# A macaron block with top-1 experts: rows gathered by token after an on-chip inversion of the permutation, and layer one's results added back by accumulating gathers

## The chip, the core and the metric

The kernel runs on one core of one Trainium2 chip. The metric is the device time of that core for one execution, in microseconds (us): the median of three runs. All times below are in us unless ns is written beside them.

## The reference, cut to what matters

The input is x, 4 sequences of 1024 tokens with 128 features. The block is a macaron: half a feed-forward layer of experts, an attention layer, and half a feed-forward layer again with the same weights.

```python
x = x + 0.5 * ffn(layernorm(x))
x = x + attn(layernorm(x))
x = x + 0.5 * ffn(layernorm(x))

def ffn(xf):                                   # D 128, FF 512, 8 experts
    logits = xf @ Wr.T + br
    expert = argmax(logits, axis=-1)           # one expert for each token
    h = relu(einsum('td,efd->etf', xf, W1) + b1[:, None, :])
    y = einsum('etf,edf->etd', h, W2) + b2[:, None, :]
    return y[expert, arange(tokens)]

def attn(x):                                   # 16 heads of 8, chunks of 128
    q, k, v = silu(x @ Wq), silu(x @ Wk), silu(x @ Wv)
    o = lightning_attention(q, k, v, slopes)   # linear, decaying, with a carried state
    o = layernorm(o) * gamma + beta
    return (o * sigmoid(x @ Wg1 @ Wg2)) @ Wo
```

## The kernel before, in words

The 4096 tokens are 32 tiles of 128 rows: eight steps (a step is 128 positions) of four tiles, one for each sequence. The rows stay in SBUF in `rows`. There are two expert passes ("layer one" and "layer two"; index 0 and 1 in the code) with the attention between them.

**Routing.** Each layer is routed in two groups of steps (`SPLIT`, line 23): 3 and 5 in layer one, 4 and 4 in layer two. VectorE takes statistics (`route_stats`, L707), normalises the rows and chooses each token's expert (`route_choose`, L744), counts them with two bf16 products on TensorE (`route_counts`, L1036) and works out for each token the place of its row in an order sorted by expert (`route_place`, L780; `slot_of`, L791). A group of n tiles has n + 7 slots of 128 places, since every expert's rows begin a new slot; both layers have 46 slots. Each slot belongs to one expert (`route_owners`, L793). A place that no token takes keeps the token number 4096.

**Sorting.** `slots_in` is a buffer in HBM with a row of 144 numbers for each place: the token's 128 features, its number, and the scale and shift of its layer norm. SP first fills it with "no token" (`fill_slots`, L290). GpSimd then scatters the rows of one tile into it with one indirect DMA (`sort_rows`, L375). When all tiles of a group are there, SP loads slot after slot into `ring` (`load_slot`, L309).

**Expert pass.** For each slot (`expert_pass`), VectorE normalises the rows (`normalise_slot`, L817), TensorE transposes them, multiplies with the expert's W1 (`up`, L1062) and W2 (`down`, L1072), ScalarE and VectorE each take half of the relu (L524, L832), and VectorE adds bias and result to the row (`add_b2`, L825; `add_y`, L839). GpSimd scatters the slot's rows by token number (`scatter`, L389), with a memset before each as a pause: in layer one to the buffer `x1` in HBM, in layer two to the output. In layer one, SP loads `x1` back into `rows` when a group's scatters have landed (`load_x1`, L326); attention reads it there.

**Attention** has eight turns, one for each step. In a turn TensorE forms the products, GpSimd the outer products of k and v and a part of the sums (`outer_part`, L277; `half_sum`, L434), VectorE multiplies with q and sums (L869, L878). The statistics and the router products of layer two follow some turns behind. After turn 6 (`ROUTE_TURN`) VectorE and TensorE route the first group of layer two.

**What sets the order.** Each engine has one stream, written out by hand; work is put between other work by dictionaries that name the slot before which it stands (the argument `between` of `expert_pass`, `hooks` of `loads`). The engines wait for each other by semaphores. GpSimd's stream is: both groups' sorts, the scatters of layer one, the turns, the sort of group 2, ten scatters, the sort of group 3, the other scatters.

## Time and profile before

| what | value |
|---|---|
| median of three runs | 468.12 (467.64 to 468.3) |
| own time of the profiled execution | 462.0 |
| its span | 460.2 |
| mean granted clock of TensorE | 0.893 |
| TensorE matmul busy | 362.2 (79%) |
| VectorE busy | 347.2 (75%) |
| GpSimd busy | 312.2 (68%) |
| ScalarE busy | 193.4 (42%) |

The span is the stretch of the profiled execution from its first to its last instruction; shares are shares of it. The granted clock is TensorE's, as a share of full speed. In rows, PE is TensorE's matmul, PEld its weight loads, DVE VectorE, ACT ScalarE, POOL GpSimd, SP the engine that issues most transfers; L and a number is the line of the kernel, and `out<-in` names what is written and read. The group numbers of the code are 0 and 1 for layer one, 2 and 3 for layer two.

### The profile page before, as it was taken

Reading aid. Unit: us, or ns where it says so; the run is one execution under the profiler, and the core shown is the slowest. Engines: PE = TensorE matmul, PEld = TensorE weight load, DVE = VectorE, ACT = ScalarE, POOL = GpSimd, SP = SyncE. Lnnn points to the kernel's source line nnn. Section 1 sums busy time; section 2 is a strip of 40 time slices with the busy share of each in tenths; the row PEclk is TensorE's granted clock in tenths of the full one; section 3 lists DMA queues with packets and bytes.
Section 4 is the critical chain, followed back from the end, with each engine's and each line's share of the span. In section 5 each row is a group of like instructions: output and inputs, shape, how many; then the busy total and the mean of one; then the engine's idle time right before and its main releaser. Section 6 shows DMA issues by size and latency. Waiting matters only on the chain.

```text
span 460.2 us, 10537 instructions
## 1 busy us (share of the span) xinstructions
PE 362.2 (79%) x2474; PEld 320.5 (70%) x2474; DVE 347.2 (75%) x1064; ACT 193.4 (42%) x590; POOL 312.2 (68%) x386
## 2 busy tenths in 40 slices
PE   5684799999989848695969778647478889299993
PEld 2673699999978636474756666535478778299992
DVE  3945477777774896979999998989857877067871
ACT  1181255555546312333463627320365345055550
POOL 1037988888986896848577776857513457887573
PEclk9555599999999997979999999959779999599997
DMA  8991667676861008700000000001164544477740
GB/s 238 304 348 66 196 205 220 189 233 194 250 192 38 18 11 225 183 2 0 2 1 0 1 1 2 0 0 59 63 185 125 150 129 130 131 213 219 211 138 1
DMA packets 54218, 56.08 MB, mean 122 GB/s; under 512 B 6828, under 2 KB 39881, under 8 KB 53904
## 3 DMA queue, kind: packets, MB, share of 16 engines
q1 hardware_dynamic: 48736, 45.85, 35.0%
q0 software_dynamic: 4992, 8.94, 5.4%
q10 hardware_dynamic: 432, 0.63, 0.5%
q8 instruction: 23, 0.38, 0.3%
q14 instruction: 35, 0.29, 0.2%
HBM read 39.69 MB, written 17.53 MB: 124 GB/s over the span
## 4 chain that ended last, share of the span: by engine, by line
PE 25%; POOL 24%; issue 23%; DVE 20%; DMA 4%; POOLq 1%; SPq 1%; ACT 0%; ACTq 0%; DVEq 0%
PE bank L1072 9%; POOL slots_in L385 9%; PE bank L1062 9%; POOL out_x L396 8%; POOL scratch L372 4%; DVE o_in L878 4%; PE bank L1120 3%; DVE st L665 2%; PE bank L1100 2%; PE bank L1154 1%; POOL x L396 1%; DVE tt L689 1%; DMA br_sb<-in_br 1%; DVE o_gT L897 1%; DVE qS L869 1%
## 5 line engine op out<-in xcount | busy, mean ns | idle before, releaser
L1062 PE MATMUL bank<-slot_xT,w_ring 128*128 128x128 f32 x736 | 104.1, 285 | 17.9 <-issue 9.8
L1062 PEld LDWEIGHTS bank<-slot_xT,w_ring 128*128 128x128 f32 x736 | 94.4, 199 | 20.7 <-issue 13.6
L385 POOL DMA_INDIRECT slots_in<-rows,slot_of x64 | 62.1, 970 | 49.1 <-DVE slot_of L791 33.0
L1120 PE MATMUL bank<-outer_all,decay_sb 128*128 128x256 f32 x256 | 70.1, 400 | 11.0 <-POOL outer_all L277 7.9
L832 DVE TENSOR_SCALAR hT_b<-bank,b_cur 128x128 f32<-128x128 f32 x184 | 55.7, 345 | 24.1 <-PE bank L1062 23.8
L372 POOL MEMSET scratch<- 128x512 f32 (+1 forms) x112 | 50.8, 453 | 29.7 <-DVE ring L839 29.0
L524 ACT ACTIVATE hT_a<-bank,b_cur 128x128 f32<-128x128 f32 x184 | 57.5, 364 | 27.3 <-PE bank L1062 26.8
L1120 PEld LDWEIGHTS bank<-outer_all,decay_sb 128*128 128x128 f32 x256 | 48.9, 200 | 28.2 <-POOL outer_all L277 9.0
L277 POOL TENSOR_TENSOR outer_all<-qkv 128x512 f32<-128x512 f32 x60 | 63.1, 1076 | 3.2 <-ACT qkv L562 3.1
L1072 PE MATMUL bank<-w_sb,hT_a 128*128 x368 | 59.6, 285 | 2.5 <-issue 0.6
L1072 PE MATMUL bank<-w_sb,hT_b 128*128 x368 | 56.6, 277 | 0.0
L396 POOL DMA_INDIRECT out_x<-ring x46 | 44.8, 975 | 15.8 <-POOL scratch L372 11.7
L878 DVE TENSOR_REDUCE o_in<-qS 128x64 f32<-128x256 f32 (+1 forms) x64 | 53.6, 857 | 0.0
L1072 PEld LDWEIGHTS bank<-w_sb,hT_a 128*128 128x128 f32 x368 | 49.1, 194 | 6.1 <-issue 5.9
L396 POOL DMA_INDIRECT x<-ring x46 | 45.7, 994 | 7.6 <-POOL scratch L372 5.9
L1072 PEld LDWEIGHTS bank<-w_sb,hT_b 128*128 128x128 f32 x368 | 49.1, 194 | 0.0
L869 DVE TENSOR_TENSOR qS<-bank,qkv 128x512 f32<-128x512 f32 x64 | 43.3, 679 | 6.2 <-PE bank L1120 6.2
L839 DVE SCALAR_TENSOR_TENSOR ring<-bank,ring 128x128 f32<-128x128 f32 x92 | 26.7, 290 | 25.4 <-PE bank L1072 24.6
L517 ACT ACTIVATE b_cur<-b_t 128x4 f32 x92 | 18.8, 205 | 62.6 <-DVE hT_b L832 59.8
L817 DVE TENSOR_SCALAR slot_n<-ring 128x128 f32<-128x128 f32 x92 | 44.0, 480 | 1.4 <-DMA ring<-slots_in 1.2
L434 POOL TENSOR_TENSOR qS<-qS 128x256 f32<-128x256 f32 x28 | 20.4, 727 | 36.2 <-DVE qS L869 36.0
L825 DVE TENSOR_TENSOR ring<-ring,b_sb 128x128 f32<-128x128 f32 x92 | 27.0, 293 | 20.1 <-DVE slot_n L817 11.2
(119 smaller groups left out, 555.8 us busy)
## 6 DMA issues: line engine op xcount, KB each, us to landing
w_ring<-in_w1t SPq DMA_DIRECT2D x92, 256.0 KB
ring<-slots_in SPq DMA_DIRECT2D x92, 72.0 KB
slots_in<-fill SPq DMA_DIRECT2D x2, 1656.0 KB, 12.9
rows<-in_x SPq DMA_DIRECT2D x8, 256.0 KB, 6.5
w_sb<-in_w2t SPq DMA_DIRECT2D x1, 2048.0 KB, 10.6
rows<-x SPq DMA_DIRECT2D x8, 256.0 KB, 4.7
slots_in<-fill SPq DMA_DIRECT2D x1, 1944.0 KB, 14.6
slots_in<-fill SPq DMA_DIRECT2D x1, 1368.0 KB, 8.8
```

The lines of the kernel that those rows point to most:

```text
L277: return eng.tensor_tensor(u_.rearrange("p (h d e) -> p h d e", d=HD, e=HD), k_.rearrange("p (h d) e -> p h d e", d=HD), v_, ALU.mult)
L372: pool.memset(scratch[k % 2][:, 0:columns], 0.0).then_inc(paused, 1)
L385: pool.indirect_dma_start(slots_in[u], bass.IndirectOffsetOnAxis(ap=slot_of[u][:, t:t + 1], axis=0), row_of(unit.first + t), None).then_in ...
L396: pool.indirect_dma_start(x1 if layer_of(G) == 0 else out, bass.IndirectOffsetOnAxis(ap=ids_in_ring(G), axis=0), in_ring(G, 0, D), None, b ...
L524: last = nc.scalar.activation(hT_a[G % 2][:, f * P:(f + 1) * P], bank_a[:, f * P:(f + 1) * P], ACT.Relu, bias=b1_cur[G % 2][:, f:f + 1])
L817: nc.vector.tensor_scalar(slot_n[G % 3][:, :], in_ring(G, 0, D), in_ring(G, SCALE_AT, SCALE_AT + 1), in_ring(G, SHIFT_AT, SHIFT_AT + 1), A ...
L832: last = nc.vector.tensor_scalar(hT_b[G % 2][:, f * P:(f + 1) * P], bank_b[:, f * P:(f + 1) * P], b1_cur[G % 2][:, 2 + f:3 + f], 0.0, ALU. ...
L869: nc.vector.tensor_tensor(qS[h % 4][:, :].rearrange("p (b a e) -> p b a e", b=BATCH, e=HD), bank[h % 3][:, :].rearrange("p (b a e) -> p b ...
L878: nc.vector.tensor_reduce(o_in[:, h * w:(h + 1) * w].rearrange("p (a e) -> p a e", e=HD), qS[h % 4][:, :].rearrange("p (a d e) -> p a e d" ...
L1062: last = mm(to[:, f * P:(f + 1) * P], w1_ring[G % W1_BUFS][:, (2 * half + f) * P:(2 * half + f + 1) * P], slot_xT[G % 2][:, :], start=True ...
L1072: last = mm(y_bank[:, 0:D], h[:, f % 2 * P:(f % 2 + 1) * P], w2_sb[:, bass.ds(expert[G] + f * D, D)], start=(f == 0), stop=(f == FB - 1))
L1120: last = mm(to, decay_sb[:, (2 * h + a) * P:(2 * h + a + 1) * P], u, start=True, stop=True)
```

## The change

Places are no longer sent to HBM by the token; instead each slot fetches its rows by token number.

- **Inversion on chip.** From the place of each token (slot number `slot_hi` and lane in the slot `slot_lo`) VectorE builds two 0/1 tables in bf16: in which slot a token is, times parts of the token's number (`invert_slots`, `invert_ids`), and in which lane (`invert_lanes`). TensorE multiplies the two, tile by tile, and so sums up for each place the number of its token (`invert`); VectorE reads it (`invert_read`) as `token_in` and, in layer two, `token_out`, which is at least 4096 where a place is empty.
- **Gathers.** SP stores the normalised rows of each step to `rows_d` (`store_rows`; in layer two the row and its normalised copy). GpSimd gathers a slot's rows from there straight into `ring` (`gather`). The fills, the sorts, the reloads of slots, the normalising of slots on VectorE, the pauses and the buffer `x1` are gone. `ring` has 28 slots instead of 24.
- **Adding back.** In layer one VectorE writes only 0.5 (y + b2) to `y_sb`; SP stores it (`store_y`), and GpSimd adds it to `rows` by gathers that accumulate (`add_back`, one per tile): three steps in the expert pass, five in turns 0 to 4.
- **Router.** TensorE's router products take the raw rows; VectorE applies scale and shift to the logits (`shift_logits`, `scale_logits`). Layer one's rows are normalised on ScalarE (`normalise_tiles`), the second group's inside the expert pass.
- **Order.** Only group 0 is routed ahead of the expert pass of layer one; group 1 is routed within it, before slots 0 to 15. Layer two's groups become 5 and 3 steps; group 2 is routed behind turn 7. GpSimd's order in layer two is 27 gathers, 17 scatters, 6 gathers, 13 pairs of a scatter and a gather, 16 scatters.

```diff
-SPLIT = ((3, 5), (4, 4))
+SPLIT = ((3, 5), (5, 3))
-ROW = 144
-RING = 24
-LOAD_SEMS = 8
+ROW = 2 * D
+RING = 28
+Y_BUFS = 4
+LOAD_SEMS = 12
...
         @block.sync
-            fill_slots(0)
-            fill_slots(1)
...
+            def store_rows(l, s):
+                u = GROUPS * l + (0 if s < SPLIT[l][0] else 1)
+                at = (s * BATCH - UNIT[u].first) * P
+                sp.wait_ge(rows_kept, l * STEPS + s + 1)
+                sp.dma_start(rows_d[u][at:at + BATCH * P, :].rearrange("(b p) w -> p b w", p=P),
+                             rows_v[:, s * BATCH:(s + 1) * BATCH, (0 if l else D):ROW]).then_inc(rows_stored[u], 16)
+            def store_y(G):
+                sp.wait_ge(y_done, G + 1)
+                if G >= Y_BUFS:
+                    wait_y_stored(sp, G - Y_BUFS)
...
+                sp.dma_start(y_d[u][at:at + P, :], y_sb[G % Y_BUFS][:, :]).then_inc(y_stored[G % Y_BUFS], 16)
...
         @block.gpsimd
+            def gather(first, end):
+                for G in range(first, end):
+                    u = unit_of(G)
+                    if first_of_unit(G):
+                        pool.wait_ge(tokens_known[u], 1)
+                        pool.wait_ge(rows_stored[u], 16 * SPLIT[layer_of(G)][u % GROUPS])
+                    if G >= RING:
+                        pool.wait_ge(xT_ready, G - RING + 1)
+                        if layer_of(G - RING) == 1:
+                            wait_scattered(pool, G - RING - LAYER_TILES)
+                    if G >= LOAD_SEMS:
+                        pool.wait_ge(slot_loaded[G % LOAD_SEMS], nth_load(G - LOAD_SEMS))
+                    j = G - UNIT[u].start
                     pool.indirect_dma_start(
-                        slots_in[u], bass.IndirectOffsetOnAxis(ap=slot_of[u][:, t:t + 1], axis=0),
-                        row_of(unit.first + t), None).then_inc(rows_sorted[u], 16)
+                        n_in_ring(G) if layer_of(G) == 0 else in_ring(G), None,
+                        rows_d[u],
+                        bass.IndirectOffsetOnAxis(ap=token_in[u][:, j:j + 1], axis=0)).then_inc(slot_loaded[G % LOAD_SEMS], 16)
+            def add_back(s):
+                u = 0 if s < SPLIT[0][0] else 1
+                if s in (0, SPLIT[0][0]):
+                    last = UNIT[u].start + UNIT[u].slots
+                    for G in range(last - Y_BUFS, last):
+                        wait_y_stored(pool, G)
+                for b in range(BATCH):
+                    t = s * BATCH + b
+                    pool.indirect_dma_start(
+                        x_of(t), None, y_d[u],
+                        bass.IndirectOffsetOnAxis(ap=slot_of[u][:, t - UNIT[u].first:t - UNIT[u].first + 1], axis=0),
+                        compute_op=ALU.add).then_inc(x1_ready[s], 16)
...
-            sort_rows(0)
-            sort_rows(1)
-            scatter(0, LAYER_TILES - LATE)
+            gather(0, 28)
+            add_back(0)
+            gather(28, 32)
+            add_back(1)
+            gather(32, 36)
+            add_back(2)
+            gather(36, LAYER_TILES)
...
         @block.vector
+            def invert_slots(u):
+                chain, tiles, slots = chains[u], UNIT[u].tiles, UNIT[u].slots
+                pos, hi, lo = slot_of_f[:, 0:tiles], slot_hi[:, 0:tiles], slot_lo[:, 0:tiles]
+                if u < GROUPS:
+                    nc.vector.tensor_copy(slot_of[u][:, :], pos).then_inc(slots_known[u], 1)
+                chain.link(nc.vector.tensor_scalar(hi, pos, 0.5 - P / 2, 1.0 / P, ALU.add, ALU.mult))
+                chain.link(nc.vector.tensor_scalar(hi, hi, ROUND, -ROUND, ALU.add, ALU.add))
+                nc.vector.scalar_tensor_tensor(out=lo, in0=hi, scalar=-float(P), in1=pos, op0=ALU.mult, op1=ALU.add)
+                chain.link(nc.vector.tensor_tensor(
+                    in_slot[:, 0:tiles * slots].rearrange("p (i s) -> p i s", s=slots),
+                    cst("lane")[:, 0:slots].unsqueeze(1).to_broadcast([P, tiles, slots]),
+                    hi.unsqueeze(2).to_broadcast([P, tiles, slots]), ALU.is_equal))
+            def invert_ids(u):
...
+            def invert_lanes(u, first, end):
+                lanes = in_lane[:, first * P:end * P].rearrange("p (i l) -> p i l", l=P)
+                ins = nc.vector.tensor_tensor(lanes, cst("lane").unsqueeze(1).to_broadcast([P, end - first, P]),
+                                              slot_lo[:, first:end].unsqueeze(2).to_broadcast([P, end - first, P]), ALU.is_equal)
+                if end == UNIT[u].tiles:
+                    ins.then_inc(placed_known[u], 1)
+            def invert_read(u):
...
-                normalise_slot(base)
                 for G in range(base - 1, end + 1):
-                    if G + 2 < end:
-                        normalise_slot(G + 2)
                     if G - base in between:
                         between[G - base]()
...
         @block.tensor
+            def invert(u):
+                pe.wait_ge(placed_known[u], 1)
+                tiles, width = UNIT[u].tiles, ways_of(u) * UNIT[u].slots
+                for i in range(tiles):
+                    last = mm(counts_bank[:, PLACED_AT:PLACED_AT + width], in_lane[:, i * P:(i + 1) * P],
+                              in_slot_id[:, i * width:(i + 1) * width], start=(i == 0), stop=(i == tiles - 1))
+                last.then_inc(placed_ready[u], 1)
```

Two places where instructions move. First GpSimd, from its last outer products of attention to the end of the program; `carry` is the attention's state, `scratch` the memset that pauses, `rows_d` the stored rows. Before (the pair of a memset and a scatter is issued ten times ahead of the second sort of 16 and 36 times behind it):

```order
L277 TENSOR_TENSOR outer_all<-qkv 128x512 x7
L412 TENSOR_TENSOR carry_new<-carry_new,const_sb 128x512
L417 TENSOR_TENSOR carry<-carry,carry_new 128x512
L385 DMA slots_in<-rows,slot_of 2944x144 x16
L372 MEMSET scratch 128x256
L396 DMA out_x<-ring 4096x128
```

And with the change (the last two lines are a pair that stands there 13 times; 16 scatters follow):

```order
L295 TENSOR_TENSOR outer_all<-qkv 128x512 x7
L429 TENSOR_TENSOR carry_new<-carry_new,const_sb 128x512
L434 TENSOR_TENSOR carry<-carry,carry_new 128x512
L384 DMA ring<-rows_d,token_in 128x256 x27
L413 DMA out_x<-ring,token_out 4096x128 x17
L384 DMA ring<-rows_d,token_in 128x256 x6
L413 DMA out_x<-ring,token_out 4096x128
L384 DMA ring<-rows_d,token_in 128x256
```

Sixteen scatters into the sorted buffer become 27 gathers, and the second group's 16 become 19 gathers that stand among the scatters of results.

Second VectorE, the routing of group 2, which stands behind turn 6 before and behind turn 7 with the change; `outer_all` is the attention's buffer, in whose space the tables lie. Before:

```order
L732 TENSOR_TENSOR logits<-bank,br_sb 128x32
L754 TENSOR_REDUCE best<-logits 128x16
...
L791 CAST slot_of<-slot_of_f 128x16
L798 TENSOR_TENSOR ended<-ends_e,const_sb 1x184
...
L805 TENSOR_SCALAR owner_ff<-owner_f 1x23
L665 BN_STATS st<-o_all 128x6 x4
```

And with the change:

```order
L832 TENSOR_REDUCE slot_of_f<-outer_all 128x20
L840 TENSOR_SCALAR slot_hi<-slot_of_f 128x20
L841 TENSOR_SCALAR slot_hi<-slot_hi 128x20
L842 SCALAR_TENSOR_TENSOR slot_lo<-slot_hi,slot_of_f 128x20
L843 TENSOR_TENSOR outer_all<-const_sb,slot_hi 128x540
L855 TENSOR_TENSOR outer_all<-outer_all,const_sb 128x20x27 x2
L857 TENSOR_SCALAR outer_all<-outer_all,const_sb 128x20x27
L861 TENSOR_TENSOR outer_all<-const_sb,slot_lo 128x2560
...
L871 COPY token_f<-bank 128x27
L872 SCALAR_TENSOR_TENSOR token_in<-bank,token_f 128x27
```

Where the places went to GpSimd as integers (L791), they now go through the tables of slots, numbers and lanes and come back from TensorE before GpSimd can use them.

## Rows read from the trace of the kernel before

**Rows 1.** Stages: from:to, length, busy us (xinstr) PE, PEld, DVE, ACT, POOL, PEclk, DMA, GB/s.
```profile
0.00:11.50 11.50, 6.51 (x56) 2.74 (x56) 3.96 (x23) 1.49 (x2) 1.35 (x9) 1.00 0.81 238
11.50:52.10 40.60, 25.08 (x141) 22.90 (x141) 26.47 (x115) 13.58 (x34) 17.86 (x20) 0.53 0.71 225
52.10:153.30 101.20, 98.30 (x799) 94.22 (x800) 72.74 (x253) 53.57 (x193) 88.86 (x116) 0.97 0.64 187
...
217.80:299.40 81.60, 65.33 (x356) 51.54 (x356) 78.93 (x185) 41.33 (x98) 59.36 (x61) 1.00 0.00 1
300.40:310.20 9.80, 4.50 (x16) 3.82 (x17) 8.61 (x26) 1.33 (x5) 4.64 (x5) 0.50 0.00 0
310.20:328.00 17.80, 11.43 (x54) 9.16 (x52) 17.63 (x43) 4.28 (x10) 13.53 (x15) 0.88 0.16 57
390.00:400.00 10.00, 0.18 (x3) 0.07 (x1) 1.07 (x3) 0.43 (x2) 8.43 (x12) 0.63 0.31 93
```

**Rows 2.** Costliest groups: instruction, count | busy us, mean ns | idle before, releaser.
```profile
L385 POOL DMA_INDIRECT slots_in<-rows,slot_of x64 | 62.1, 970 | 49.1 <-DVE slot_of L791 33.0
...
L396 POOL DMA_INDIRECT out_x<-ring x46 | 44.8, 975 | 15.8 <-POOL scratch L372 11.7
...
L869 DVE TENSOR_TENSOR qS<-bank,qkv 128x512 f32<-128x512 f32 x64 | 43.3, 679 | 6.2 <-PE bank L1120 6.2
...
L817 DVE TENSOR_SCALAR slot_n<-ring 128x128 f32<-128x128 f32 x92 | 44.0, 480 | 1.4 <-DMA ring<-slots_in 1.2
```

**Rows 3.** Timeline of GpSimd, first sort: start, us, instruction [idle before <-releaser].
```profile
29.80 1.11 POOL L385 DMA_INDIRECT slots_in<-rows,slot_of  x1 [27.90 <-DVE slot_of L791]
...
43.88 1.01 POOL L385 DMA_INDIRECT slots_in<-rows,slot_of  x1 [0.30 <-issue]
```

**Rows 4.** Timeline of VectorE, routing of group 0.
```profile
10.24 0.18 DVE L677 TENSOR_TENSOR mean<-st 128x12 f32<-128x12 f32 x1
...
23.33 0.25 DVE L754 TENSOR_REDUCE best<-logits 128x12 f32<-128x96 f32 x1
...
28.63 0.17 DVE L791 CAST slot_of<-slot_of_f 128x12 int32<-128x12 f32 x1
```

**Rows 5.** Timeline of TensorE: routing, and first products of slots in both passes.
```profile
28.82 1.09 PE L1026 MATMUL bank<-const_sb,normed 128*128 128x128 f32 x4
...
31.28 1.09 PE L1026 MATMUL bank<-const_sb,normed 128*128 128x128 f32 x4
...
52.07 2.04 PE L1062 MATMUL bank<-slot_xT,w_ring 128*128 128x128 f32 x8 [1.84 <-DMA w_ring<-in_w1t]
...
424.42 1.06 PE L1062 MATMUL bank<-slot_xT,w_ring 128*128 128x128 f32 x8
...
426.32 1.06 PE L1062 MATMUL bank<-slot_xT,w_ring 128*128 128x128 f32 x8
```

**Rows 6.** DMA issues: transfer, queue, count, median us from issue to landing.
```profile
slots_in<-rows,slot_of POOLq DMA_INDIRECT x64, 2.3
```

**Rows 7.** Timeline of VectorE, start of turn 1.
```profile
176.81 0.87 DVE L665 BATCH_NORM_STATS2 st<-rows 128x6 f32<-128x128 f32 x4 [4.93 <-DMA rows<-x]
```

**Rows 8.** Timeline of GpSimd in one attention turn.
```profile
245.13 0.73 POOL L434 TENSOR_TENSOR qS<-qS 128x256 f32<-128x256 f32 x1 [0.90 <-DVE qS L869]
...
248.85 0.73 POOL L434 TENSOR_TENSOR qS<-qS 128x256 f32<-128x256 f32 x1 [1.77 <-DVE qS L869]
```

**Rows 9.** Timeline of GpSimd, around the second sort's end and at the end.
```profile
395.10 0.99 POOL L396 DMA_INDIRECT out_x<-ring  x1 [0.17 <-POOL scratch L372]
396.58 0.98 POOL L396 DMA_INDIRECT out_x<-ring  x1 [0.16 <-POOL scratch L372]
...
453.82 0.97 POOL L396 DMA_INDIRECT out_x<-ring  x1 [0.43 <-issue]
```

**Rows 10.** Timeline of VectorE, start of the second expert pass.
```profile
335.31 0.34 DVE L817 TENSOR_SCALAR slot_n<-ring 128x128 f32<-128x128 f32 x1
```

**Rows 11.** Timeline of GpSimd there, with its idle time ahead of the row.
```profile
342.98 0.31 POOL L372 MEMSET scratch<- 128x256 f32 x1 [12.93 <-DVE ring L839]
```

More of the change, by code:

```diff
@@ L182, in build @@
         owner_fb = sb("owner_fb", [1, LAYER_TILES], I32)
-        slot_of = [sb(f"slot_of{u}", [P, UNIT[u].tiles], I32) for u in range(UNITS)]
+        slot_of = [sb(f"slot_of{u}", [P, UNIT[u].tiles], I32) for u in range(GROUPS)]
+        token_in = [sb(f"token_in{u}", [P, UNIT[u].slots], I32) for u in range(UNITS)]
+        token_out = [sb(f"token_out{u}", [P, UNIT[u].slots], I32) for u in range(GROUPS, UNITS)]
         AHEAD, OUTPUT, ROUTED = 0, BATCH, 2 * BATCH
@@ L349, in _ @@
[L349 to L355 removed]
+                    if layer_of(first) == 0 and first <= G - 2 < end:
+                        store_y(G - 2)
+                    if G - first in hooks:
+                        hooks[G - first]()
@@ L450, in attention @@
                     decay_keys(n)
-                late(1)
                 half_sum(n, 3)
@@ L482, in _ @@
+            scatter(LAYER_TILES, LAYER_TILES + EARLY_RESULTS)
+            gather(UNIT[3].start, UNIT[3].start + GATHERS_FIRST)
+            rest = UNIT[3].slots - GATHERS_FIRST
+            for i in range(rest):
+                G = LAYER_TILES + EARLY_RESULTS + i
+                scatter(G, G + 1)
+                gather(UNIT[3].start + GATHERS_FIRST + i, UNIT[3].start + GATHERS_FIRST + i + 1)
+            scatter(LAYER_TILES + EARLY_RESULTS + rest, LAYERS * LAYER_TILES)
         @block.scalar
@@ L705, in small, with route_stats @@
                 ins.then_inc(chain, 1)
-            def route_stats(g):
-                tiles = UNIT[g].tiles
-                for c in range(SPLIT[0][g]):
+            def route_stats(g, first, end):
+                for c in range(first, end):
                     r = UNIT[g].first // BATCH + c
@@ new lines, in invert_ids @@
+            def invert_ids(u):
+                tiles, slots, first, ways = UNIT[u].tiles, UNIT[u].slots, UNIT[u].first, ways_of(u)
+                hit = in_slot[:, 0:tiles * slots].rearrange("p (i s) -> p i s", s=slots)
+                ids = in_slot_id[:, 0:tiles * ways * slots].rearrange("p (i k s) -> p i k s", k=ways, s=slots)
+                numbers = [cst("lane")[:, 0:tiles], cst("tile_id")[:, first:first + tiles]]
+                for k in range(ways - 1):
+                    nc.vector.tensor_tensor(ids[:, :, k + 1], hit, numbers[k].unsqueeze(2).to_broadcast([P, tiles, slots]),
+                                            ALU.mult)
+                nc.vector.tensor_scalar(ids[:, :, 0], hit, cst("row_id"), None, ALU.mult)
```

467 lines of the change are left out of this document (248 added, 219 removed).

## The prediction, made before the changed kernel had run

> **What bounds the kernel now.** I read the stage table first, then the costliest groups, then the timelines at the seams between stages. The stage table [rows 1] is to show that no engine is full everywhere. Up to 52.1 us nothing but routing happens: TensorE is busy 25 of 40.6 us there at a granted clock of 0.53 (the lower of its two levels, 1.2 GHz), after 1.00 in the first 11.5 us. The layer-one expert pass, 52.1 to 153.3, is TensorE's (98.3 of 101.2 us). The attention turns are VectorE's (78.9 of 81.6 us in four turns, so 20.4 a turn). Then come three holes: 9.8 us of routing between turns 6 and 7, 10 us of nothing on TensorE at 390, and the end.
>
> The groups [rows 2] give GpSimd's price: an indirect DMA occupies it 0.970 to 0.975 us, whether it scatters rows (L385) or results (L396), 576 or 512 bytes a row. Following one another without pauses, twelve of them start from 29.80 to 43.88 [rows 3], that is 1.28 us each (I use 1.27, without the first's slower start). These scatters wait for `slot_of`, which ends VectorE's chain from the first statistics step at 10.24 over choosing an expert (23.33) to the place (28.63) [rows 4]. The layer-one pass then begins at 52.07 [rows 5], 23.4 us after the places are known: twelve scatters, 2.3 us to landing [rows 6], a reload and a weight load. After the pass, turn 1 waits 4.93 us for layer one's results to come back from HBM [rows 7].
>
> **The change, part by part.** All against the profiled execution: span 460.2, own time 462.0. The median of the runs is 468.12, 6.1 us above that, and I carry this distance over.
>
> *Start to the first expert product: -20 us.* Removed: both fills of the slot buffers on SP's queue, twelve scatters, the wait for all of them, normalising before the router product. Added on the path: four logit operations, and the inversion. Statistics end where they do now at the latest (10.24), the norm chain takes 2.8 us as now, copies and logit operations 1.8: choosing begins at 14.8 instead of 23.33. From there to the places 5.3 us, as in [rows 4]. The inversion for 12 tiles and 19 slots has 228 columns four times and 1536 once; L869 does 512 columns in 0.679 us [rows 2], so 1.4 and 2.0 us, with 0.6 for high and low part, some 1.5 for twelve small matmuls (an estimate between the 0.1 and 0.3 us of such bf16 products) and 0.5 to read: 26.1. TensorE may be later: at its low clock one router step takes 2.46 us (28.82 to 31.28) [rows 5], eight of them from 5.5 us end at 25.2, and the inverting matmuls stand behind all of them. I take tokens known at 27.5, one gather and its landing 1.0 + 2.3, transpose and copy 1.2: 32 against 52.07. Bounds: 28.5 (rows landing early, full clock) and 37 (low clock, row stores queued behind the 2 MB of W2 on SP): -23.6 to -15.
>
> *Layer-one pass: +6 us.* The pass loses 46 normalisations (L817, 480 ns) and 46 additions from VectorE, gains a store of each result on SP, and takes group 1's routing and inversion into tiles 0 to 15 and its normalising (two activations a tile) on ScalarE into tiles 0 to 9. A steady tile costs TensorE 1.90 us (424.42 to 426.32) [rows 5]; VectorE has up to 1.3 us more in these tiles, of which about 0.7 is covered by what L817 leaves and the rest is not: 0.4 x 15 = 6. GpSimd generates 46 gathers and 12 adds, 58 x 1.27 = 74 us, less than the pass; but the twelve adds stand between gathers, and tiles 36 on may find theirs 1 to 2 us late. Group 1's gathers wait for the tokens of tile 15 and are needed at tile 19: about 8 us for a 4 us need. Bounds 0 (all covered) and +12 (nothing covered).
>
> *Attention: 0 us.* Gone: the reload and its 4.93 us wait [rows 7]. New: 20 adding gathers on GpSimd in turns 0 to 4, four a turn, 5.1 us. The trace has no accumulating transfer; the nearest rows are the scatters, 0.97 busy and 1.27 apart, and I take that. A turn leaves GpSimd about 5.5 us, (81.6 - 59.4) / 4 [rows 1], in waits such as 0.90 and 1.77 us [rows 8]. The adds stand before the half sum that now waits 0.90, so that half sum, and VectorE's sum behind it, come some 1.3 us later, in four turns: +5.2. Turn 0 swaps six scatters with pauses for four adds: even. Bounds: -5 (all hidden), +10 (1.8 us more in each turn than I take).
>
> *From the end of turn 6 to the end: -4 us.* Now: 9.8 us of routing, then 328.0 to 460.2, which makes 142.0. The groups become 5 and 3 steps, and group 2's routing moves behind turn 7, where nothing covers it: 6.5 us for choice and places of 160 columns, 0.6, then 540 columns four times and 2560 once, 2.8 + 3.4, twenty matmuls and their waits 2, reading 0.5: 16. Then GpSimd has 27 gathers, 17 scatters, 6 gathers, 13 pairs, 16 scatters in a fixed order: 92 indirect DMAs, which I follow at 1.27: 116.8. From the end of the last one to the span's end now is 460.2 - 454.8 = 5.4 [rows 9]. Together 138.2. TensorE is not late there: its 46 tiles, at 2.3 us for the first 27 and 1.9 then, end some 9 us before GpSimd's last scatter, which replaces the hole of 10 us at 390 [rows 1]. Queued behind a late gather would be the scatters, and behind them nothing but the end. Bounds: 1.14 apart (0.97 and the 0.17 that the trace shows before a scatter behind a pause) is -11.5; 1.48 (395.10 to 396.58) [rows 9] is +19. TensorE's own end limits the first to about -9, and idle waits within that order soften neither.
>
> Sum: -20 + 6 + 0 - 4 = **-18 us**, span 442, own time 444, median **450**.
>
> **A rule against it.** The trace shows VectorE's L817 at 480 ns on average [rows 2] and at 340 in a stretch of 12.9 us in which GpSimd is idle [rows 10, 11], while the indirect DMAs keep to 0.97: VectorE pays for the overlap. The Trainium skill ("SBUF — State Buffer", Who interferes with whom) says that whichever starts first holds a shared port for its whole instruction, so that a copy or tensor_scalar on VectorE can keep GpSimd from writing descriptors. Row and rule differ on who waits; by the rule the sum would be -12, by the row -18.
>
> **Rivals.**
> - *Held descriptors.* VectorE's inversion has about fifteen copies, casts and tensor_scalars a group; if each kept GpSimd waiting by 0.4 us, pass two's order of 92 would end 6 us later: 456. Against it: the 0.97 of L385 and L396 in busy and quiet stretches alike.
> - *Dear indirect DMAs: slower.* A gather, or an adding one, may cost GpSimd more than a scatter; nothing in the trace shows either. On the path are 46 gathers after turn 7 and 16 adds in turns 1 to 4: 62 x e. The gain of 18 is gone at e = 0.29, a spacing of 1.56 us; at e = 0.5 it is 468 + 13 = 481.
> - *Adds not hidden.* If GpSimd's four adds lengthen each of five turns by all their 5.1 us, that is +20 on the forecast: 470, just slower.
> - *Covered throughout.* TensorE keeps its full clock through the router steps, the pass hides the routing, the turns hide the adds, and TensorE sets pass two's end: -23.6 + 0 - 5 - 9: 431.
> - *Tokens too late.* The change is to let the pass start before group 1 is routed; if its tokens come only when tile 19 is due, TensorE stands still for 6 to 10 us, as at 390: 458.
>
> **How the numbers follow.** Forecast 0.56 (its own range 440 to 460), covered throughout 0.15, held descriptors 0.08, late tokens 0.03: faster, 0.82. Dear DMAs 0.10, adds not hidden 0.05: slower, 0.15. The 0.03 left is a gain just eaten up; 0.2%, or 0.9 us, is about what a measurement of this kernel can tell from none. The range reaches into the fast case and to the nearer slow one: 434 to 472.
>
> **What would show it.** First product of the layer-one pass at 28 to 37 us instead of 52.07; tiles 0 to 15 of it at 2.2 to 2.6 us, then 1.9; no DMA wait before turn 1, turns 1 to 4 at 21 to 22 us and 5 and 6 at 20.4; 16 us from turn 7 to the first gather; then GpSimd without idle time to the end at 1.27 a DMA, and no hole on TensorE. Wrong it is if a gather or an add shows more than 1.1 us busy, if turns 1 to 4 pass 23 us, or if TensorE waits at tile 19.

## The result: slower by 4 to 5%

The changed kernel takes 485.83 us in the median of ten runs (480.64 to 491.43), the kernel before 466.7 in ten (458.96 to 468.85): a ratio of 1.05, with a 95% interval of 1.0415 to 1.0584. The ratios here and below count only the faster executions of either kernel; the two medians are 4.1% apart. The forecast was 450 with a range to 472. The profiled execution has a span of 485.6 against 460.2, 25.4 us more. The medians differ by 19.1 only: the profiled execution took 487.6 with the change, 1.8 above the median, and 462.0 before, 4.7 below it.

The stage table of the kernel after, cut at the first and the last first-product (a slot's product with W1) of the layer-one pass, at the choice of experts behind turn 7 and at the first gather of layer two (columns as in [rows 1]):

```profile
0.00:33.84 33.84, 26.35 (x177) 24.52 (x177) 20.98 (x100) 11.73 (x26) 4.87 (x10) 1.00 0.69 215
33.84:72.84 39.00, 35.15 (x270) 32.69 (x270) 25.22 (x84) 22.33 (x80) 14.01 (x15) 1.00 0.78 216
72.84:149.53 76.69, 65.04 (x524) 62.32 (x523) 30.70 (x116) 35.32 (x128) 46.40 (x41) 0.96 0.63 156
149.53:344.10 194.57, 144.85 (x669) 116.88 (x667) 160.87 (x358) 70.24 (x152) 137.16 (x127) 0.86 0.10 22
344.10:358.56 14.46, 2.71 (x26) 2.39 (x27) 13.27 (x40) 0.79 (x3) 0.00 (x0) 0.50 0.11 36
358.56:485.60 127.04, 101.24 (x850) 97.19 (x848) 69.14 (x264) 54.58 (x199) 90.46 (x92) 0.92 0.59 169
```

The same cuts in the kernel before lie at 52.07, 147.91 and 328.0, with the 9.8 us of routing between turns 6 and 7 counted to the end there. This gives the balance:

| stage | before | after | difference | forecast |
|---|---|---|---|---|
| start to first expert product | 52.1 | 33.8 | -18.2 | -20 |
| layer-one pass, first to last first-product | 95.8 | 115.7 | +19.9 | +6 |
| attention to the end of turn 7 | 170.3 | 194.6 | +24.3 | 0 |
| routing of group 2 to the end | 142.0 | 141.5 | -0.5 | -4 |

The gain at the start is there. The pass and the turns take it back twice over. Part of the loss of the pass comes early, in the 39.0 us that the second row of the stage table gives for the first 15 tiles; in the kernel before these take 31.43:

```profile
52.07:83.50 31.43, 31.34 (x247) 30.69 (x248) 21.35 (x71) 15.79 (x59) 28.27 (x39) 0.91 0.70 208
```

The costliest groups name the operation that no row of before had shown:

```profile
L384 POOL DMA_INDIRECT ring<-rows_d,token_in x92 | 88.0, 956 | 105.8 <-DVE token_in L872 78.9
...
L398 POOL DMA_INDIRECT rows<-y_d,slot_of x32 | 49.7, 1552 | 11.8 <-issue 8.2
...
L413 POOL DMA_INDIRECT out_x<-ring,token_out x46 | 46.4, 1008 | 14.0 <-issue 12.2
```

A gather (L384) occupies GpSimd as long as a scatter did [rows 2]; the adding gather (L398, an "add" from here on) occupies it 1.55 us. In GpSimd's timeline of the pass, shown next, the four adds of a step start 1.87 apart (87.81 to 93.41):

```profile
28.48 1.12 POOL L384 DMA_INDIRECT ring<-rows_d,token_in  x1 [27.21 <-DVE token_in L872]
...
73.74 0.94 POOL L384 DMA_INDIRECT ring<-rows_d,token_in  x1 [21.62 <-DVE token_in L872]
...
87.81 1.59 POOL L398 DMA_INDIRECT rows<-y_d,slot_of  x1 [3.13 <-DMA y_d<-y_sb]
...
93.41 1.54 POOL L398 DMA_INDIRECT rows<-y_d,slot_of  x1 [0.30 <-issue]
95.25 0.99 POOL L384 DMA_INDIRECT ring<-rows_d,token_in  x1 [0.30 <-issue]
...
107.73 0.99 POOL L384 DMA_INDIRECT ring<-rows_d,token_in  x1 [0.30 <-issue]
```

GpSimd first stands still for 21.6 us until group 1's tokens are known, and then has everything to do at once: the gathers of slots 28, 32 and 36 stand behind four adds each. TensorE transposes a slot's rows (L1182) just ahead of the first product (L1190) of the slot before. Its timeline shows the transposes of slots 28 and 32 waiting for their gathers, and with them the first products of slots 27 and 31, which would come 1.9 us after those of slots 26 and 30:

```profile
94.06 1.06 PE L1190 MATMUL bank<-slot_xT,w_ring 128*128 128x128 f32 x8
...
99.10 0.33 PE L1182 MATMUL bank<-const_sb,ring 128*128 128x128 f32 x1 [3.09 <-DMA ring<-rows_d,token_in]
99.27 1.06 PE L1190 MATMUL bank<-slot_xT,w_ring 128*128 128x128 f32 x8
...
104.96 1.06 PE L1190 MATMUL bank<-slot_xT,w_ring 128*128 128x128 f32 x8
...
112.17 0.47 PE L1182 MATMUL bank<-const_sb,ring 128*128 128x128 f32 x1 [5.25 <-DMA ring<-rows_d,token_in]
112.44 1.92 PE L1190 MATMUL bank<-slot_xT,w_ring 128*128 128x128 f32 x8
```

In a turn the adds stand in one place. GpSimd's timeline of turn 2, and of the start of turn 3, shows that the half sums behind them no longer wait (0.90 and 1.77 in [rows 8]), while waits of 2.77 and 0.75 remain where no add stands:

```profile
204.01 0.73 POOL L451 TENSOR_TENSOR qS<-qS 128x256 f32<-128x256 f32 x1 [2.77 <-DVE qS L954]
204.70 2.10 POOL L295 TENSOR_TENSOR outer_all<-qkv 128x512 f32<-128x512 f32 x2
206.94 1.55 POOL L398 DMA_INDIRECT rows<-y_d,slot_of  x1
...
212.54 1.54 POOL L398 DMA_INDIRECT rows<-y_d,slot_of  x1 [0.30 <-issue]
213.52 1.32 POOL L451 TENSOR_TENSOR qS<-qS 128x256 f32<-128x256 f32 x1
...
221.05 0.72 POOL L451 TENSOR_TENSOR qS<-qS 128x256 f32<-128x256 f32 x1 [0.75 <-DVE qS L954]
```

The stage table by turns (a turn reckoned from one decay of the keys on GpSimd, L422, to the next; here turns 2 and 3, which have adds, and 5 and 6, which have none) shows the price, and that turns without adds are long too, at a granted clock of 0.69 and 0.85:

```profile
188.51:214.19 25.68, 16.77 (x79) 13.21 (x78) 20.88 (x46) 8.21 (x17) 21.03 (x20) 0.93 0.09 11
214.19:239.85 25.66, 18.78 (x82) 14.67 (x82) 20.81 (x46) 9.79 (x22) 20.99 (x21) 0.80 0.15 31
...
265.58:287.66 22.08, 15.94 (x68) 13.59 (x67) 18.67 (x42) 9.22 (x21) 15.34 (x16) 0.69 0.10 28
287.66:310.53 22.87, 19.51 (x92) 16.14 (x91) 19.18 (x45) 10.31 (x23) 14.80 (x16) 0.85 0.07 24
```

The theory from here: the adding gathers' price and place make GpSimd the bound of turns 1 to 4 and of the middle of the pass, where late tokens have crowded its work. Rivals: that the price is one of reading or writing there and not of adding; that the order is at fault and not the price; that TensorE's clock made the turns long.

### The profile page after: what moved, and what is told of

It reads as the page before. It is cut to its first block, busy times and chain, and to the rows that moved or that the text cites. A ratio compares the mean times of both kernels' runs of the same rounds, so it can differ in the third digit from the quotient of the medians.

```text
span 485.6 us, 10238 instructions
## 1 busy us (share of the span) xinstructions
PE 375.3 (77%) x2508; PEld 336.0 (69%) x2508; DVE 320.2 (66%) x959; ACT 195.0 (40%) x586; POOL 292.9 (60%) x284
## 4 chain that ended last, share of the span: by engine, by line
PE 33%; POOL 29%; issue 22%; DVE 7%; DMA 3%; DVEq 1%; ACT 1%; POOLq 0%; ACTq 0%
PE bank L1200 14%; PE bank L1190 12%; POOL outer_all L295 11%; POOL rows L398 9%; PE bank L1152 3%; POOL qS L451 2%; POOL carry_new L429 2%; PE bank L1146 2%; POOL ring L384 2%; DMA ring<-rows_d,token_in 2%; POOL carry L434 2%; PE bank L1182 2%; POOL kd L422 2%; DVE st L688 1%; POOL out_x L413 1%
## 5 line engine op out<-in xcount | busy, mean ns | idle before, releaser
L384 POOL DMA_INDIRECT ring<-rows_d,token_in x92 | 88.0, 956 | 105.8 <-DVE token_in L872 78.9
L1190 PE MATMUL bank<-slot_xT,w_ring 128*128 128x128 f32 x736 | 105.5, 287 | 4.9 <-DVE hT_b L912 4.7
L1190 PEld LDWEIGHTS bank<-slot_xT,w_ring 128*128 128x128 f32 x736 | 96.0, 202 | 7.5 <-DVE hT_b L912 6.5
L1248 PE MATMUL bank<-outer_all,decay_sb 128*128 128x256 f32 x256 | 72.8, 413 | 8.6 <-POOL outer_all L295 6.4
L1248 PEld LDWEIGHTS bank<-outer_all,decay_sb 128*128 128x128 f32 x256 | 50.8, 208 | 25.5 <-issue 7.1
L398 POOL DMA_INDIRECT rows<-y_d,slot_of x32 | 49.7, 1552 | 11.8 <-issue 8.2
L413 POOL DMA_INDIRECT out_x<-ring,token_out x46 | 46.4, 1008 | 14.0 <-issue 12.2
L451 POOL TENSOR_TENSOR qS<-qS 128x256 f32<-128x256 f32 x28 | 26.2, 937 | 36.1 <-DVE qS L954 36.1
L1182 PE MATMUL bank<-const_sb,ring 128*128 128x128 f32 x92 | 26.7, 290 | 17.6 <-DMA ring<-rows_d,token_in 15.8
L530 ACT ACTIVATE slot_xT<-bank 128x128 f32<-128x128 f32 x92 | 25.0, 272 | 30.2 <-PE bank L1182 27.2
L514 ACT ACTIVATE o_n<-o_all,shift,rstd 128x128 f32<-128x128 f32 x32 | 13.2, 482 | 49.6 <-DVE shift L725 49.6
L1256 PE MATMUL bank<-carry,qdT 128*128 128x128 f32 x64 | 12.6, 358 | 22.7 <-issue 17.6
```

Source lines behind the costliest of these rows:

```text
L384: pool.indirect_dma_start(n_in_ring(G) if layer_of(G) == 0 else in_ring(G), None, rows_d[u], bass.IndirectOffsetOnAxis(ap=token_in[u][:, j ...
L398: pool.indirect_dma_start(x_of(t), None, y_d[u], bass.IndirectOffsetOnAxis(ap=slot_of[u][:, t - UNIT[u].first:t - UNIT[u].first + 1], axis=0),
L413: pool.indirect_dma_start(out, bass.IndirectOffsetOnAxis(ap=token_out[u - GROUPS][:, at:at + 1], axis=0), x_in_ring(G), None, bounds_check ...
L1182: nc.tensor.transpose(xT_bank[:, 0:P], n_in_ring(G), ident).then_inc(xT_ready, 1)
L1190: last = mm(to[:, f * P:(f + 1) * P], w1_ring[G % W1_BUFS][:, (2 * half + f) * P:(2 * half + f + 1) * P], slot_xT[G % 2][:, :], start=True ...
L1248: last = mm(to, decay_sb[:, (2 * h + a) * P:(2 * h + a + 1) * P], u, start=True, stop=True)
```

## Experiments

"The changed kernel" is 485.83 in all comparisons. Ratios are against the kernel before on the same chip; its medians there lie between 465.7 and 466.7.

### No adds in the turns

Steps 3 to 7 get no layer-one result; the twelve adds in the pass stay.

```diff
-                if SPLIT[0][0] + n < STEPS:
-                    add_back(SPLIT[0][0] + n)
...
-                        dve.wait_ge(x1_ready[k + 2], 16 * BATCH)
+                        if k + 2 < SPLIT[0][0]:
+                            dve.wait_ge(x1_ready[k + 2], 16 * BATCH)
```

> Left out: the adding gathers of the attention turns (steps 3 to 7 get no layer-one result); the twelve in the expert pass stay. Theory (the adding gathers, 1.55 us busy and 1.86 apart, make GpSimd the bound of the turns): turns 1 to 4 fall from 25.7 us to 20.3 to 20.6, turn 0 and turns 5 and 6 lose what they have over 20.4 too, because TensorE no longer idles into its lower clock; attention as a whole from 194.6 to about 170, the kernel some 23 to 26 us faster than the changed one, about 460. Rival (the turns are long because of something else that the change brought: the stored rows, the clock, the buffers): turns stay at 22.5 or more and the kernel gains less than 12 us.

Measured: 457.97, 27.9 us less than the changed kernel (ratio 0.9916, 0.9872 to 0.9961). Attention takes 171.3 instead of 194.6, 23.3 of the 27.2 us between the profiled spans; another 5.3 lie in the pass (110.4 instead of 115.7), which the edit does not touch. Its stage table by turns (here turns 2, 3, 4 and 5):

```profile
174.11:194.44 20.33, 15.44 (x81) 11.95 (x80) 19.78 (x48) 8.49 (x18) 14.82 (x17) 1.00 0.01 1
194.44:214.76 20.32, 15.15 (x80) 11.70 (x79) 19.77 (x48) 9.71 (x22) 14.80 (x16) 1.00 0.08 26
214.76:237.44 22.68, 19.32 (x92) 15.96 (x91) 19.91 (x49) 10.22 (x23) 14.81 (x17) 0.85 0.07 24
237.44:260.32 22.88, 19.53 (x92) 16.16 (x91) 19.86 (x48) 10.31 (x23) 14.78 (x16) 0.85 0.08 24
```

Without the adds turns 2 and 3 are 20.3 us, so they are what lengthened these. That the later turns would be 20.4 as well did not hold: they take 22.7 and 22.9 at a clock of 0.85, with no adds anywhere near.

### Plain gathers in place of adding ones

```diff
-                        bass.IndirectOffsetOnAxis(ap=slot_of[u][:, t - UNIT[u].first:t - UNIT[u].first + 1], axis=0),
-                        compute_op=ALU.add).then_inc(x1_ready[s], 16)
+                        bass.IndirectOffsetOnAxis(ap=slot_of[u][:, t - UNIT[u].first:t - UNIT[u].first + 1], axis=0)).then_inc(x1_ready[s], 16)
```

> All 32 adding gathers become plain gathers of the same rows in the same places (the sum is left out). Theory (the accumulation is what GpSimd pays for): busy 0.95 and 1.25 apart like the gathers of slots; four of them 5.0 us instead of 7.4, so turns 1 to 4 at 23.2 to 23.4 and the two waits of TensorE in the pass 2.4 us shorter each; 12 to 17 us faster than the changed kernel, 469 to 474. Rival (the price comes from where they read or write: rows of y from HBM, or a strided place in SBUF): still 1.55 and 1.86, the time that of the changed kernel within 3 us.

Measured: 462.87, 23 us less (ratio 0.9977, 0.9918 to 1.0036). Its groups:

```profile
L384 POOL DMA_INDIRECT ring<-rows_d,token_in x92 | 88.7, 964 | 107.4 <-DVE token_in L871 80.6
...
L398 POOL DMA_INDIRECT rows<-y_d,slot_of x32 | 30.5, 952 | 12.8 <-issue 8.1
```

Same rows read, same place written, same position in the stream: 952 ns instead of 1552. It is the accumulation that GpSimd pays for. The total gained more than the 12 to 17 us expected. In the profiled executions attention is 12.2 us shorter and the pass 10.3, where I had reckoned with about 10 and 5; that the pass varies by 5 us without any edit to it (110.4 and 115.7 above) is part of this.

### All gathers first, then earlier tokens, then earlier rows

Three steps, each on top of the last, all in the layer-one pass:

```diff
-            gather(0, 28)
-            add_back(0)
-            gather(28, 32)
-            add_back(1)
-            gather(32, 36)
-            add_back(2)
-            gather(36, LAYER_TILES)
+            gather(0, LAYER_TILES)
+            add_back(0)
+            add_back(1)
+            add_back(2)
```

> Same instructions, one order changed: all 46 gathers of the layer-one pass before the first adding gather. Theory (slots 28, 32 and 36 waited because their gathers stood behind four adds each): no wait of TensorE there; the first 8 adds then end at about 124, so VectorE's first statistics of attention, before slot 38, wait 6 to 10 us for them instead; the pass ends some 4 to 8 us earlier than 149.5. Rival (the order does not matter, GpSimd has too much to do after 73.7 in any order): the last first-product of the pass stays at 149.5 within 2 us.

Measured: 480.72 (ratio 1.0394, 1.021 to 1.0579), last first-product at 142.54, 7 us earlier. The waits for the rows of slots 28, 32 and 36 are gone, and VectorE waits for the adds instead (4.33 us for step 1's, before slot 38): as expected.

```diff
-                8: lambda: route_place(1), 9: lambda: invert_slots(1), 10: lambda: invert_ids(1),
-                11: lambda: invert_lanes(1, 0, 7), 12: lambda: invert_lanes(1, 7, 14),
...
+                3: lambda: (route_read_counts(1), route_count(1)), 4: lambda: (route_rank(1), route_place(1)),
+                5: lambda: (invert_slots(1), invert_ids(1)), 6: lambda: invert_lanes(1, 0, 10),
```

> As the run with all gathers first, and group 1's routing and inversion packed into slots 0 to 9 instead of 0 to 15 (same instructions). Theory (GpSimd idled 21.6 us, 52 to 73.7, for group 1's tokens, and that is what it lacks later): the first gather of group 1 at 61 to 66, all gathers done by 100, adds by 123, no wait of TensorE or VectorE for GpSimd; the last first-product at 133 to 139, the kernel 11 to 16 us faster than the changed one. Rival (VectorE or TensorE sets the pass): the pass still ends after 143.

Measured: 478.72 (ratio 1.0353, 1.017 to 1.0537), last first-product at 140.69. Neither theory nor rival: the tokens were known at 62.7, but GpSimd waited on, to 70.7. The wait for the tokens had covered a second one, for the stored rows, as the run after this one shows:

```profile
70.71 0.95 POOL L384 DMA_INDIRECT ring<-rows_d,token_in  x1 [18.53 <-issue]
```

```diff
-            loads(0, LAYER_TILES, {0: load_attention_weights, 3: lambda: store_rows(0, 3), 5: lambda: store_rows(0, 4),
-                                   7: lambda: store_rows(0, 5), 9: lambda: store_rows(0, 6), 11: lambda: store_rows(0, 7)})
+            loads(0, LAYER_TILES, {0: load_attention_weights, 1: lambda: store_rows(0, 3), 3: lambda: store_rows(0, 4),
+                                   5: lambda: store_rows(0, 5), 7: lambda: store_rows(0, 6), 9: lambda: store_rows(0, 7)})
```

> As the run with early tokens, but SP stores group 1's five steps of rows two slots earlier each (before slots 1, 3, 5, 7, 9). In the run before, the tokens were known at 62.7 and the first gather of group 1 began at 70.7, when the last stored rows (issued at 67.0) had landed. Theory (the stored rows had become what GpSimd waits for): first gather of group 1 at 64 to 67, the adds of step 1 end 4 to 6 us earlier, VectorE's wait before slot 38 (4.1 us) gone, last first-product at 136 to 138 instead of 140.7, 3 to 5 us faster than that run, 474 to 476. Rival: the stores are held by the loads of W1 in front of them and land no earlier; nothing changes.

Measured: 476.95 (ratio 1.0253, 1.0158 to 1.0349), and the first gather of group 1 moved 4 us:

```profile
66.70 0.94 POOL L384 DMA_INDIRECT ring<-rows_d,token_in  x1 [14.57 <-issue]
```

The last first-product is at 137.58, as expected; the median is 1 us above the range. The pass now takes 103.5 instead of 115.7. In the four other runs that leave the pass as it is (no adds in the turns, the two with spread adds, the last one below) it takes 110.4 to 113.8, so 7 to 12 us of a loss of 15 to 20 were order and crowding. The remaining 8 are about the 7.6 us that the first 15 tiles of the changed kernel lose, where group 1's routing stands between them; no run takes that routing out.

### The adds spread over the turn

```diff
+                if mine:
+                    add_back(s, 0, 2)
                 half_sum(n, 0)
...
                 half_sum(n, 3)
+                if mine:
+                    add_back(s, 2, 3)
...
                 half_sum(n, 6)
+                if mine:
+                    add_back(s, 3, 4)
```

> The changed kernel, but in turns 1 to 4 the four adding gathers no longer stand in one place: two before the first half sum, one before the third, one after the last. Theory (it is GpSimd's total, 14.8 + 7.4 = 22.2 us a turn against VectorE's 20, that binds, and the one place adds the waits on top): turns 1 to 4 at 22.3 to 23.5 instead of 25.7, 9 to 14 us faster than the changed kernel, 472 to 477. Rival (a chain through GpSimd sets the turn wherever the adds stand): 25 us or more, within 4 us of the changed kernel.

Measured: 496.78, 11 us slower than the changed kernel (ratio 1.0677, 1.0594 to 1.0759), turns 2 to 5 at 27.2 to 29.3. Both ideas missed. The timeline of GpSimd and VectorE, in turn 2, shows why:

```profile
219.92 0.68 DVE L962 TENSOR_TENSOR qS<-bank,qkv 128x512 f32<-128x512 f32 x1
220.11 1.56 POOL L398 DMA_INDIRECT rows<-y_d,slot_of  x1
220.52 6.36 DVE L733 SCALAR_TENSOR_TENSOR shift<-mean,rstd 128x12 f32<-128x12 f32 x1
221.12 5.72 POOL L295 TENSOR_TENSOR outer_all<-qkv 128x512 f32<-128x512 f32 x5
226.80 1.06 DVE L971 TENSOR_REDUCE o_in<-qS 128x64 f32<-128x512 f32 x1
```

An operation on 12 columns lasts 6.36 us, until GpSimd's five outer products are over. The Trainium skill ("SBUF — State Buffer", Who interferes with whom) says that a VectorE instruction with two inputs in SBUF contends with a GpSimd instruction that reads SBUF, and this operation has two; the page tells of single instructions, the row shows one held through a run of them. In the changed kernel, with no add just ahead, the same operation takes 0.50 beside the same five products (at 196.65 and 222.32). So the next run moved the adds so that none stands in front of the five products:

```diff
+                if mine:
+                    add_back(s, 2, 3)
                 half_sum(n, 1)
...
                 if mine:
-                    add_back(s, 2, 3)
+                    add_back(s, 3, 4)
                 half_sum(n, 4)
...
                 half_sum(n, 6)
-                if mine:
-                    add_back(s, 3, 4)
```

with one add before the second and one before the third half sum that GpSimd makes.

> As the run with the adds spread, but none stands directly ahead of the five outer products any more: two before GpSimd's first half sum of a turn, one before its second, one before its third. In the run before, a VectorE operation on 12 columns (0.50 us in other turns) lasted 6.36 us, from just behind the add to the end of the five outer products that followed it. Theory (an indirect DMA followed without a gap by GpSimd's own sums keeps VectorE out until GpSimd pauses): no VectorE operation of that kind above 3 us in turns 1 to 4, these turns at 22.5 to 25 instead of 27.2 to 28, the kernel 10 to 20 us faster than that run, 477 to 487. Rival (spreading itself costs, by more waits): turns stay at 26.5 or more.

Measured: 477.53 (ratio 1.0243, 1.0114 to 1.0373), turns 2 to 4 at 22.9, 23.0 and 24.1. In turns 1 to 4 the longest such operation has 3.30 us, a little over the 3 I gave, and the others 2.4 at most. That this instruction was held behind the add is shown by its going; what holds it inside the chip is not. Place alone is thus worth 8 and 11 us: 477.5 with these places, 485.8 with all four adds together, 496.8 with one ahead of the outer products.

### Fetch, then add on GpSimd

With the three steps of the pass as above; the layer-one results land in a half of the ring that layer one does not use:

```diff
                     pool.indirect_dma_start(
-                        x_of(t), None, y_d[u],
+                        y_back[s % 2][:, b], None, y_d[u],
...
-                        compute_op=ALU.add).then_inc(x1_ready[s], 16)
+                        ).then_inc(y_landed[s], 16)
+            def add_back(s):
+                pool.wait_ge(y_landed[s], 16 * BATCH)
+                pool.tensor_tensor(x_of_step(s), x_of_step(s), y_back[s % 2], ALU.add).then_inc(y_added, 1)
```

> Full result. The layer-one results come back by plain gathers into free halves of the ring's rows, and GpSimd adds each step with one sum of 128x512 (1.27 us in the trace for such a sum); early tokens, rows stored early and all gathers first as in the runs before; in turns 1 to 4 the fetches stand two before the first half sum, one before the second and one before the third that GpSimd makes, the sum after the last. Theory (price of the accumulation, its place, and the late tokens are all there is to the loss): turns 1 to 4 at 20.8 to 22.5, last first-product of the pass at 134 to 138, span 445 to 456, own time 447 to 460: faster than both kernels. Rival (the adding back costs as much by any way, since GpSimd is full): turns at 24 or more, 468 or more.

Measured: 463.14 (ratio 0.9946, 0.9892 to 0.9999), 23 us less than the changed kernel; the last first-product at 136.05. Turns 2 to 4 fell less than expected, to 22.5, 22.6 and 23.5, at clocks of 0.77 to 0.85, and so the time is above the range that I gave. With the adds at the same places (the run before) these turns took 22.9, 23.0 and 24.1, so in a turn the place was worth more than the cheaper way of adding.

### TensorE's idle places filled

Matrix products that nobody reads, three before the product with the carried state and six before the transposes of the output, in each turn from 1 on:

```diff
+            def fill_turn(k, count):
...
+                wait(pe, onT_copied, k - 1)
+                for _ in range(count):
+                    mm(bank[3][:, 0:256], ident, const_sb[:, 0:256], start=True, stop=True)
```

> The fetch-then-add version with matrix products that nobody reads put into TensorE's two idle places of each turn (three of 256 columns before the product with the carried state, six before the transposes of the output). Theory (the last 1 to 2.5 us of each turn are TensorE's lower clock: 0.77 to 0.92 granted in turns 1 to 6, its products twice as long in a stretch of 6 us): clock at 0.97 or more in turns 1 to 6, turns 5 and 6 at 20.4 to 20.8, turns 1 to 4 at 20.8 to 21.8, 6 to 12 us faster than that version, 451 to 457. Rival (GpSimd and VectorE set these turns, the clock only shows their waits): within 3 us of it, 460 to 466.

Measured, on top of the fetch-then-add version: 456.67 (ratio 0.9824, 0.9736 to 0.9913). With all its work done, no other version of the change has an interval that lies clearly below 1. Its turns 2, 4, 5 and 6:

```profile
170.82:193.37 22.55, 20.62 (x102) 15.77 (x101) 22.01 (x47) 8.37 (x18) 20.35 (x21) 1.00 0.05 13
...
215.94:238.51 22.57, 20.80 (x109) 16.16 (x109) 22.12 (x48) 10.21 (x22) 20.36 (x21) 1.00 0.12 36
238.51:259.81 21.30, 19.54 (x105) 15.46 (x105) 20.85 (x49) 10.10 (x22) 17.46 (x18) 1.00 0.10 32
259.81:280.10 20.29, 19.81 (x110) 16.20 (x109) 19.07 (x45) 10.08 (x23) 14.80 (x16) 1.00 0.08 26
```

The clock is full, and turn 6, which has no fetches, is 20.3 again. Turns 2 to 4 stay at 22.6, where 20.8 to 21.8 were expected: there GpSimd is busy 20.4 us and VectorE 22.0. So the total came out as the theory said, but for these turns the rival is nearer. The control, the same filler in the kernel before:

> The kernel before with the same filler products in its turns: the control for the run before it. Theory: its profiled execution had the full clock in turns 3 to 6 already, so only turns 1 and 2 (24.3 and 22.5, the reload) can gain; within 3 us of its fast executions (459 to 469), more likely at their lower end, since an execution with low-clock turns would lose 2.4 us for each. Rival (the filler pays in any kernel): 452 or less.

Measured: 459.82 (ratio 0.9885, 0.9795 to 0.9974), within the theory's range. Its turn 2 falls from 22.5 at a clock of 0.85 to 20.3:

```profile
181.42:201.75 20.33, 18.83 (x98) 14.97 (x97) 19.78 (x48) 7.99 (x17) 14.82 (x17) 1.00 0.49 128
```

So some 7 of the 10 us that the filled version gains on the kernel before are to be had there too. What the change, mended, is worth is nearer to 456.67 against 459.82: 3 us, without an interval of its own. The filler in the changed kernel itself:

> The changed kernel itself with the filler products of the two runs before in its turns, and nothing else. Theory (turns 1 to 4 are GpSimd's chain, 25.7 us with the adds in it, whatever TensorE's clock; only turns 5 and 6, at 22.1 and 22.9, are long because of the clock): turns 1 to 4 stay at 25.4 to 25.8, turns 5 and 6 fall to 20.3 to 20.9, 3 to 6 us faster than the changed kernel, 480 to 483. Rival (the lower clock is what made the turns long, the adds only set it off): turns 1 to 4 at 23 or less, 12 us or more.

Measured: 487.15 (ratio 1.0456, 1.035 to 1.0561): no gain, where 3 to 6 us were expected. Its turns 2, 4, 5 and 6:

```profile
189.26:215.11 25.85, 21.40 (x103) 17.51 (x102) 20.61 (x46) 8.21 (x17) 21.02 (x21) 0.93 0.09 11
241.63:268.66 27.03, 23.03 (x111) 18.91 (x110) 20.84 (x47) 10.24 (x24) 21.02 (x20) 0.87 0.14 30
268.66:290.00 21.34, 17.22 (x82) 14.32 (x81) 18.49 (x41) 8.45 (x19) 15.36 (x16) 0.84 0.10 29
290.00:310.32 20.32, 20.09 (x110) 16.49 (x109) 18.99 (x45) 10.12 (x22) 14.84 (x17) 1.00 0.08 27
```

The turns without adds came down, to 21.3 and 20.3 (20.3 to 20.9 expected); those with adds grew, by 0.2, 0.9 and 1.3 in turns 2 to 4, which took most of it back. Why they grew stays open. The filler did not bring these turns to the full clock (0.93, 0.87, 0.87), so this run alone does not rule out that the clock made them long; but in the changed kernel turns 2 and 3 take 25.68 and 25.66 at 0.93 and 0.80, so their length did not follow it.

## Why the prediction was wrong, point by point

- **Start, -20 forecast, -18.2 measured.** Right, through each step: choosing at 15.3 (14.8), tokens at 28.2 (27.5), first product at 33.8 (32). One reason in it stays open: I put the router step's 2.46 us [rows 5] to the low clock. It takes 2.45 again (four transposes begin at 14.44, the next four at 16.89), with a granted clock of 1.00 in the table; but the four transposes last 1.09 us here as they did there, and 0.60 at 151.31, so in this stretch the table's clock and the durations do not agree.
- **Layer-one pass, +6 forecast, +19.9 measured.** The first part came near: the first 15 tiles in 39.0 us are 2.60 each (2.2 to 2.6 forecast), 7.6 more than before where I added 6, and tile 19 did not wait. The working of that 6 has a slip: up to 1.3 us with 0.7 covered leaves up to 0.6 a tile, not 0.4. What failed is "tiles 36 on may find theirs 1 to 2 us late": slots 28, 32 and 36 came 3.3, 5.6 and 3.0 us late, 11.9 together. I had summed GpSimd's 58 transfers to 74 us, "less than the pass", and not laid them along the time: 19 of them come before 52, then there is a wait to 73.7, and the rest, 39 with twelve dear ones, must keep pace with TensorE. Earlier tokens and rows and another order gave 7 to 12 us back.
- **Attention, 0 forecast, +24.3 measured.** The step that failed is "the nearest rows are the scatters, 0.97 busy and 1.27 apart, and I take that". An add is 1.55 busy and 1.86 apart, so four are 7.4 us instead of 5.1. The next part failed too: of 5.1 us of adds I let 1.3 remain, as if the turn's waits would take up the other 3.8. By that, 7.4 would have left 3.6; 5.3 was measured: of the 5.5 us of waits in a turn 3.5 (2.77 and 0.75 in the rows above) remain at places where no add stands, so the adds could take up only 2.0. Laid along the turns: +4.8 up to the decay of the keys in turn 0, -0.5 and +3.2 in turns 1 and 2 (24.3 before, with the reload, and 22.5, which the filled kernel before puts to the clock and not to the reload), +5.3 each in 3 and 4, +1.7 and +2.6 in 5 and 6 at the lower clock, +1.9 from there on.
- **End, -4 forecast, -0.5 measured.** Routing took 14.5 (16), the 92 indirect DMAs 118.2 (116.8) without a pause, as forecast. From the last one's end to the span's end it is 8.8 us and not 5.4; no run tells why. The bounds that I gave for this stage, -11.5 and +19, are about 92 times the difference in spacing: they are distances from the -4 and not from the kernel before.
- **From the profiled execution to the median, +6.1 carried over.** The changed kernel's profiled execution took 487.6, 1.8 above its median, so this distance did not carry over. The 0.9 us that I said a measurement can tell is too small as well: the ten runs of the kernel before spread from 458.96 to 468.85.
- **The rivals.** The one that came nearest is "dear indirect DMAs": it gave 481 at 0.5 us over a scatter. It was right on the sign and on the class of price, but it charged gathers and adds alike. Gathers cost nothing extra; adds cost 0.58 more each. At a chance of 0.10 it was rated too low for an operation that no row had shown, and the range ended below it. "Adds not hidden" gave +20 for the turns, near the 24.3 that attention lost, but by luck: it had 5.1 us of adds and nothing hidden, where there were 7.4 and 2.0 of them hidden. "Tokens too late" did not come as described, since tile 19 did not wait; the late tokens cost time further on. "Held descriptors" did not decide anything: GpSimd's transfers in pass two stay at 0.94 to 1.06, but for one of 1.48.

## What to carry to other kernels

Before an engine's total is called less than its stage, lay its instructions along the time with the waits in front of them: work that cannot start early is crowded later, and in a fixed order the cheap urgent items stand behind the dear ones. An operation that no trace shows should be measured by itself before twenty of them are put on an engine with 5.5 us of slack a turn; four plain gathers and one sum made shorter turns here than four gathers that add, by 0.4 to 0.7 us at the same places, and where they stood mattered more. Behind a wait that is taken away there can be the next one: here the stored rows behind the tokens.

## What the runs showed of the hardware

- An indirect DMA that accumulates occupies GpSimd 1.55 us for 128 rows of 512 bytes, the same without accumulating 0.95, a gather of 1024-byte rows 0.96. In a run of them 0.30 us lie between one and the next.
- VectorE can lose far more than one instruction's time to GpSimd: 6.36 us for an operation of 0.50, when an indirect DMA stood directly ahead of five outer products on GpSimd; beside the same products without it, 0.50. What holds it inside the chip is not shown.
- TensorE's granted clock fell to 0.50, the lower of its two levels, within turns (from 227 to 230 us in turn 4 of the run without adds, for one, after 3 us in which it was busy 1.34) that have as many matmuls as others at 1.00. In that run turns 4 and 5, with 92 each, took 22.7 and 22.9; in the kernel before turn 4, with 92 as well, took 20.4:

```profile
225.38:245.81 20.43, 16.66 (x92) 13.10 (x92) 19.98 (x49) 10.39 (x25) 14.80 (x16) 1.00 0.00 1
```

- With TensorE's idle places filled, turns 2 to 6 of the fetch-then-add version and of the kernel before were at 1.00. In the changed kernel the same filler left turns 2 to 5 at 0.84 to 0.93.
